# Two staging buffers for each kind of value block, statistics a quad further ahead, and the transposed rows copied by ScalarE

### Which function is being tuned?

```python
def attention_layer(x, w_qkv, w_dw, temperature, w_proj):      # x is [8, 192, 128, 128]
    qkv = einsum('bchw,oc->bohw', x, w_qkv)                    # 1x1 convolution, 192 -> 576
    qkv = conv3x3_depthwise(qkv, w_dw)                         # one 3x3 filter per channel
    q, k, v = split(qkv, 3)                                    # each [b, 4 heads, 48, 128*128]
    attn = softmax(l2norm(q) @ l2norm(k).T * temperature)      # 48x48 per head
    return w_proj @ (attn @ v)                                 # 1x1 convolution, 192 -> 192

x = x + attention_layer(group_norm(x), ...)                    # 32 groups
x = x + conv_1x(group_norm(x), ...)                            # a kernel of 1x255 columns, per channel
```

### What was edited?

Each kind of value block gets a second buffer: even quads keep buffers 3 and 4, odd quads use buffers 0 and 1, which hold Q/K rows in the other stage. Each buffer has its own semaphore for landed stores. `copy_transposed` moves from VectorE to ScalarE. The last value quad's statistics, the sums over them and the first normalised quad of the next image move one tile earlier, so that each of the last four value tiles makes one Q/K quad of the next image (before: none, one, one, two). TensorE opens the Gram banks just ahead of the first Gram tile, and no longer at the start of the image. The loads for the attention matrix now also wait for the stores of the first six value quads.

```diff
-        y_stored = [sem(f"y_stored{t}") for t in range(NB)]
+        y_stored = [sem(f"y_stored{t}") for t in range(NQ)]
+        yv_stored = [[sem(f"yv_stored{t}_{odd}") for odd in range(2)] for t in range(NV)]
...
+        def v_unit(n, t, bank, odd, pairs):
+            return n, t, bank, t - NQ if odd else t, yv_stored[t - NQ][odd], pairs
...
         def ahead_units(it, s):
-            made = {(MAIN, 0): (), (MAIN, 1): (0,), (MAIN + 1, 0): (1,), (MAIN + 1, 1): (2, 3)}[it, s]
-            return [(n, t, V_SET[(t + 1) % 3]) for n in made for t in range(NQ)]
+            n = (it - MAIN) * 2 + s
+            return [q_unit(n, t, V_SET[(t + 1) % 3]) for t in range(NQ)]
...
             def y_high(b, slot):
-                for n, t, bank in slot:
+                for n, t, bank, buf, stored, done in slot:
                     m = BLOCKS[t][1] - BLOCKS[t][0]
-                    act.wait_ge(y_stored[t], 16 + (b * LOADS + n) * 16)
+                    act.wait_ge(stored, 16 + (b * (LOADS if t < NQ else LOADS // 2) + done) * 16)
                     act.wait_ge(y_full, unit(b, n, t) + 1)
-                    nc.scalar.activation(ystage[0:m, t, :, 0, 1:1 + W], rows(bank[0:m, :]), ACT.Copy).then_inc(y_hi, 1)
+                    nc.scalar.activation(ystage[0:m, buf, :, 0, 1:1 + W], rows(bank[0:m, :]), ACT.Copy).then_inc(y_hi, 1)
...
+            def copy_transposed(b, it, s, rp):
+                act.wait_ge(t_full, 1 + (b * TILES + it * 2 + s) * PAIRS_T + rp + 1)
+                nc.scalar.activation(vt[:, 2 * rp:2 * rp + 2, :].rearrange("p r c -> p (r c)"),
+                                     misc[0][:, :].bitcast(f16)[:, 0:6 * P], ACT.Copy).then_inc(t_copied, 1)
+
+            def between_copies(b, it, s, owner, units):
+                for rp in range(2):
+                    copy_transposed(b, it, s, rp)
+                    y_high(owner, units[rp:rp + 1])
+
             def values(b, it, s, first=False):
+                if not first:
+                    copy_transposed(b, *before(it, s), 2)
                 for q in range(BANKS_V):
                     value_high(b, it, s, q)
                     if not first:
                         z_pair(b, *before(it, s), q)
...
                 pointwise(b, q_slot(it, 1, late))
+                if opening:
+                    pe.wait_ge(y_split, 3 + unit(b, EARLY_Q, 0))
+                    settled(pe)
+                    gram_edge(True)
                 gram_tile(b, it, 0, TOUT)
...
             def image(b, first, ahead):
                 pe.wait_ge(z_copied, 2 + b * (H // 2))
                 pe.wait_ge(z_split, PAIRS_T + b * (H // 2))
-                pe.wait_ge(y_split, 3 + unit(b, EARLY_Q, 0))
                 settled(pe)
-                gram_edge(True)
...
-            def copy_transposed(b, it, s, rp):
-                dve.wait_ge(t_full, 1 + (b * TILES + it * 2 + s) * PAIRS_T + rp + 1)
-                nc.vector.tensor_copy(vt[:, 2 * rp:2 * rp + 2, :].rearrange("p r c -> p (r c)"),
-                                      misc[0][:, :].bitcast(f16)[:, 0:6 * P]).then_inc(t_copied, 1)
...
+                values_stored(b, EARLY_V // 2, EARLY_V // 2)
                 sp.wait_ge(gram_closed, b + 1)
                 sp.dma_start(select.rearrange("p h i m -> p (h i m)"), select_in).then_inc(attn_loaded, 16)
```

More of the change, by code:

```diff
@@ L41 @@
 PER = 3
-EARLY_Q, EARLY_V, EARLY_S = 4, 6, 5
+EARLY_Q, EARLY_V = 4, 6
 MAIN = ITERS - 2
@@ L399, in store_y @@
             def store_y(b, slot):
-                for n, t, _ in slot:
+                for n, t, _, buf, stored, _ in slot:
                     c0, c1 = BLOCKS[t]
@@ L451, in q_refill @@
                 elif late and ahead:
-                    for n in early(it, i):
-                        after_stats(b + 1, n)
-                        load(b + 1, quad((0, 0), n + 2), 2)
+                    n = (it - MAIN) * PER + i
+                    after_stats(b + 1, n)
+                    load(b + 1, quad((0, 0), n + 2), 2)
             def v_refill(b, u, i):
-                after_stats(b + 1, quad(u, EARLY_S + i)[0])
-                if isinstance(turn(u), int) and turn(u) == MAIN - 1 and i > 0:
-                    load(b + 1, quad((0, 0), i - 1), 3)
+                after_stats(b + 1, quad(u, 2 * PER + i)[0])
+                if isinstance(turn(u), int) and turn(u) == MAIN - 1:
+                    load(b + 1, quad((0, 0), i), 3)
                 else:
-                    load(b + 1, quad(u, EARLY_S + 2 + i), 2)
+                    load(b + 1, quad(u, 2 * PER + 2 + i), 2)
             def q_turn(b, u, late, ahead):
@@ L509, in v_late @@
                         store_y(b + 1, ahead_units(it, s))
-                        for n in ahead_quads(it, s):
-                            after_norm(b + 1, n)
-                            load(b + 1, quad((0, 0), n + 2), 3)
+                        refill_norm(b + 1, (it - MAIN) * 2 + s + 1)
             def image(b, ahead):
@@ L557, in _, with clear_borders @@
             nc.gpsimd.memset(ones[:, :], 1.0).then_inc(pads_zero, 1)
-            def clear_borders(blocks):
+            def clear_borders(first, end):
                 for side in (0, WP - 1):
-                    nc.gpsimd.memset(ystage[:, 0:blocks].rearrange("p t r s w -> p (t r s) w")[:, :, side:side + 1], 0.0)\
+                    nc.gpsimd.memset(ystage[:, first:end].rearrange("p t r s w -> p (t r s) w")[:, :, side:side + 1], 0.0)\
                         .then_inc(borders, 1)
@@ L707, in q_turn @@
                 tile_high(b, it, 1, range(0, BANKS_T))
+                if late and it == MAIN:
+                    for t in range(NV):
+                        act.wait_ge(y_stored[t], 16 + (b + 1) * LOADS * 16)
+                        settled(act)
                 step(b, q_slot(it, 2, late), b, q_norm(u, 2, late))
+            def copy_transposed(b, it, s, rp):
[6 more added lines that the diff above has]
+                    y_high(owner, units[rp:rp + 1])
             def values(b, it, s, first=False):
+                if not first:
+                    copy_transposed(b, *before(it, s), 2)
                 for q in range(BANKS_V):
@@ L714, in values, with v_main @@
                         z_pair(b, *before(it, s), q)
-            def v_main(b, u, first=False):
+            def v_main(b, u, ahead, first=False):
                 it = turn(u)
-                for s in range(2):
[L719 to L737, removed]
-                        if ahead:
[L739 to L745, removed]
@@ new lines, in v_main @@
+                last = ahead and isinstance(it, int) and it == MAIN - 1
+                values(b, it, 0, first)
+                if first:
+                    act.wait_ge(borders, 4 * (b + 1))
+                    settled(act)
+                units = v_units(u, 0)
+                between_copies(b, it, 0, b, units)
+                y_high(b, units[2:])
+                units = v_units(u, 1)
+                if last:
+                    copy_transposed(b, *before(it, 1), 2)
+                    value_high(b, it, 1, 0)
+                    z_pair(b, *before(it, 1), 0)
+                    value_high(b, it, 1, 1)
+                    root(b * 2 + 2, GROUPS + 2)
+                    z_pair(b, *before(it, 1), 1)
+                    value_high(b, it, 1, 2)
+                    z_pair(b, *before(it, 1), 2)
+                    y_high(b, units)
+                    copy_transposed(b, it, 1, 0)
+                    copy_transposed(b, it, 1, 1)
+                    normalise_hi(b + 1, quad((0, 0), 0))
+                else:
+                    values(b, it, 1)
+                    between_copies(b, it, 1, b, units)
+                    y_high(b, units[2:])
@@ new lines, in v_late @@
+            def v_late(b, u, ahead):
+                it = turn(u)
+                if ahead and it == MAIN:
+                    act.wait_ge(borders, 4 * (b + 1) + 2)
+                    settled(act)
+                    for t in range(NV):
+                        act.wait_ge(yv_stored[t][1], 16 + (b + 1) * (LOADS // 2) * 16)
+                        settled(act)
+                for s in range(2):
+                    values(b, it, s)
+                    units = ahead_units(it, s) if ahead else []
+                    norm = quad((0, 0), (it - MAIN) * 2 + s + 1)
+                    for rp in range(2):
+                        copy_transposed(b, it, s, rp)
+                        y_high(b + 1, units[rp:rp + 1])
+                        if ahead:
+                            normalise_hi(b + 1, norm, range(rp, rp + 1))
+                    if it == ITERS - 1 and s:
+                        copy_transposed(b, it, s, 2)
+                        z_pair(b, it, s, 0)
+                    if ahead:
+                        normalise_hi(b + 1, norm, range(2, 3))
+                    y_high(b + 1, units[2:])
@@ L772, in _ @@
             for n in range(EARLY_Q):
-                step(0, [(n, t, V_SET[t]) for t in range(NQ)], 0, quad((0, 0), n + 1))
```

(67 more changed lines are left out.)

195 lines of the change are left out of this document (94 added, 101 removed).

### What does the profiler show before the change?

The page is one execution under the profiler, slowest core; times in us unless marked ns, Lnnn a source line. Parts: engine busy times, 40 slices in busy tenths (PEclk is TensorE's granted clock), DMA queues, the critical chain, the costliest instruction groups (busy, mean ns, idle before and its releaser), DMA issues. The chain is left out here.

```text
span 6580.9 us, 224675 instructions
## 1 busy us (share of the span) xinstructions
PE 5770.6 (88%) x87058; PEld 4843.9 (74%) x87058; DVE 3797.0 (58%) x7960; ACT 2935.6 (45%) x6260; POOL 1667.5 (25%) x1682
## 2 busy tenths in 40 slices
PE   1898889988998899888998899889988899977787
PEld 0787778777886778777877788677877787867777
DVE  6555565556555655556555665565555654555665
ACT  0443344334443444334433444344433443457777
POOL 7002520054004500252005400450025201631111
PEclk9999999999999999999999999999999999989998
DMA  6785679666885688567966698568856795569998
GB/s 149 198 217 159 178 191 217 172 173 180 214 212 148 174 206 216 160 182 187 217 176 173 183 220 205 160 169 208 221 155 183 194 218 144 157 194 296 296 303 262
DMA packets 1067181, 1294.28 MB, mean 197 GB/s; under 512 B 109616, under 2 KB 875776, under 8 KB 1036032
## 3 DMA queue, kind: packets, MB, share of 16 engines
q1 hardware_dynamic: 1041152, 1187.92, 67.8%
q0 software_dynamic: 25600, 100.67, 5.3%
HBM read 774.16 MB, written 514.22 MB: 196 GB/s over the span
## 5 line engine op out<-in xcount | busy, mean ns | idle before, releaser
L804 PE MATMUL bank<-bands,space 128*128 128x96 f16 x57024 | 2632.2, 208 | 244.7 <-DVE rows_sp L1135 182.4
L804 PEld LDWEIGHTS bank<-bands,space 128*128 128x128 f16 x57024 | 2544.2, 99 | 353.5 <-DVE rows_sp L1135 202.7
L1116 DVE TENSOR_TENSOR space<-bank,space 128x512 f16<-128x512 f32 (+1 forms) x1280 | 881.1, 689 | 1323.9 <-ACT space L649 1323.2
L649 ACT ACTIVATE space<-bank 128x512 f16<-128x512 f32 (+1 forms) x1280 | 767.7, 600 | 1579.2 <-DMA yv_scratch<-space 756.1
L1130 DVE TENSOR_TENSOR rows_sp<-bank,rows_sp 128x384 f16<-128x384 f32 x1056 | 572.5, 556 | 699.5 <-ACT rows_sp L665 687.5
L665 ACT ACTIVATE rows_sp<-bank 128x384 f16<-128x384 f32 x1056 | 511.1, 491 | 993.4 <-PE bank L804 989.3
L794 PE MATMUL bank<-xa_hi,w 128*128 (+3 forms) x2560 | 774.7, 384 | 62.2 <-issue 29.9
L602 POOL MEMSET space<- 128x384 f32 x8 | 3.3, 418 | 3119.9 <-DVE m L1199 3119.9
L794 PE MATMUL bank<-xb,w 128*128 (+3 forms) x2560 | 766.2, 381 | 0.0
L593 POOL TENSOR_TENSOR sq<-space 128x384 f32<-128x384 f32 x512 | 423.6, 827 | 1059.8 <-ACT space L683 1012.6
L1476 ACT ACTIVATE mixed_out<-bank,shift,t_sd 128x128 f32<-128x128 f32 x1536 | 556.0, 475 | 176.9 <-PE bank L1458 115.5
(11 more groups left out here) (149 smaller groups left out, 8029.7 us busy)
## 6 DMA issues: line engine op xcount, KB each, us to landing
space<-y_scratch SPq DMA_DIRECT2D x176, 1560.0 KB, 7.6
y_scratch<-space SPq DMA_DIRECT2D x768, 260.0 KB, 8.7
space<-yv_scratch SPq DMA_DIRECT2D x176, 780.0 KB, 4.5
stage<-in_x SPq DMA_DIRECT2D x480, 256.0 KB, 4.7
zin<-z_scratch SPq DMA_DIRECT2D x64, 1536.0 KB, 7.7
out<-mixed_out POOLq DMA_DIRECT2D x64, 1536.0 KB, 9.0
z_scratch<-space SPq DMA_DIRECT2D x168, 576.0 KB, 5.0
stage<-in_x SPq DMA_DIRECT2D x736, 128.0 KB, 5.0
```

The source lines that it names most:

```text
L649: nc.scalar.activation(ystage[0:m, t, :, 0, 1:1 + W], rows(bank[0:m, :]), ACT.Copy).then_inc(y_hi, 1)
L804: last = nc.tensor.matmul(bank[:, i * BAND:(i + 1) * BAND], tile[:, g_in + i, y_low, dx:dx + W], bands[:, w_low, g_band + i, dx, :], start ...
L1116: nc.vector.tensor_tensor(ystage[0:m, t, :, 1, 1:1 + W], rows(bank[0:m, :]), ystage[0:m, t, :, 0, 1:1 + W], ALU.subtract).then_inc(y_split, 1)
```

### How fast was the old version?

| | before |
|---|---|
| median of 3 executions | 6570.9 us (6563.69 to 6587.17) |
| the profiled execution | 6582.62 us, span 6580.9 us |
| TensorE matmul busy | 5770.6 us (88%) |
| VectorE busy | 3797.0 us (58%) |
| ScalarE busy | 2935.6 us (45%) |
| GpSimd busy | 1667.5 us (25%) |
| granted TensorE clock, mean | 0.963 of full speed |
| value stage of the second image, 1287 to 1620 us: TensorE busy | 287.61 of 333.00 us |
| the stage before it, 900 to 1287 us: TensorE busy | 369.28 of 387.00 us |

### What happened to the run time?

Run time went down by 2.7%.

The kernel after takes 6396.09 us (6384.98 to 6400.59, four executions) beside 6568.5 us (6563.69 to 6587.17) for the kernel before. The ratio is 0.973, with a 95% interval of 0.9707 to 0.9753: 172 us less. The profiled execution has a span of 6396.5 us, 184 us under that of before.

The account below looks back on a forecast made before the run. TensorE was taken to bound the first layer, so only its idle time could be won. Terms of 165 + 40 + 20 + 10 - 25 gave 210 us less: 6361 us, 6300 to 6450 in 8 cases of 10.

Parts of the forecast that it names:

- the largest term: Value stage: with two buffers ScalarE's store wait goes, and nearly all TensorE's 182.4 us low-part wait; 165 us counted.
- the 25 us of costs that were named: ScalarE's ordered list and TensorE's clock: 15 us off for splits late behind a copy, 10 us for a slightly lower clock.
- Spreading the quads at the image's end: Image's end: even quads and later Gram banks remove the pile of six blocks; 40 of 67.6 us counted.
- The attention stage: Its first transposition no longer waits for a store-delayed value block: 20 of 34.5 us, select loads taking the rest back.
- The copies: TensorE's waits for transposed copies: 10 of 41.0 us won, as the copy itself gets slower, an estimated 0.8 us on ScalarE.
- late splits: ScalarE's ordered list: splits coming late behind a copy, 15 us taken off the gain.
- The clock: TensorE, denser, would run at a slightly lower clock: 10 us taken off the gain.
- The stronger rival: Copies lengthen ScalarE's list; TensorE waits as before, 0.3 us more per tile: 53 us more, about 6624; slower by over 0.3%: 0.04.

### Why was the prediction right, and where it missed?

The prediction was 6361 us (6300 to 6450), 210 us less; measured were 6396 us, 172 less. The direction, the range and the mechanism of the largest term held, the balance of terms did not: a cost of 82 us was left out, and without it the change gains 255 us, 45 more than forecast. The two errors have opposite signs, so it is in part luck that the total came within 38 us of the forecast.

**The main cause: ScalarE no longer waits for the store of the same buffer.** This was the first and largest term, and it holds. With everything else of the change kept and the second buffer taken away, the kernel took 6674.7 us instead of 6396.1, so the buffers are worth 279 us on top of the rest; with the copies on VectorE and a short TensorE loop they are worth 254.5 us (6533.3 to 6278.8 us). Both include what the new schedule loses without them. What they are worth by themselves is seen in the first 16 of the 22 value tiles, which make the same blocks in the old schedule and the new one. Over the eight images these tiles took 1817.8 us before, and with two buffers and the short loop 1598.6 us with the copies on ScalarE and 1598.5 with them on VectorE, on a second chip: 219 us from the second buffer (TensorE's loop was short before, too). In the first image TensorE was busy in 205 of 230 us before, and in all of 199 us after. With one buffer and the copies on ScalarE that stretch took 231.3 us, as before (231.0). ScalarE's 756.1 us of waiting for value stores in front of the high parts went (23.8 us in seven waits in front of a copy are still put down to them), and, over the whole run, TensorE's wait for the low part of the value taps went from 182.4 to 28.3 us, 154 us where 165 were forecast.

**The missed step: the costs were put at 25 us and named only ScalarE's list and the clock.** The change also doubled the body of TensorE's loop over the value stage, from two tiles to four. It was to be seen in the full diff (the cut one leaves these lines out) and was not priced. In the second to seventh image this body was loaded again while it ran: instruction loads rose from 266 to 423 packets, TensorE stood about 5 us at 11 of the 16 returns of the loop, and in the 6 us behind one such gap the granted clock was 0.64, so that 36 taps took 3.06 us instead of 1.69. With TensorE's loop put back to one turn alone the kernel took 6313.7 us, 82 us less than with the change as it was made. That is the size of the missed term. Without it the change gains 255 us (6568.5 to 6313.7) where 210 were forecast: the 25 us of costs that were named did not show, and the gains, forecast at 235 us, were sized about 20 us too small.

The Trainium skill, in "Runtime: NRT & Kernel Launch", section "Instruction fetch mechanics", says that a taken branch whose target lies outside the current window of two pages, of 256 instructions each, has to wait until the target's page is fetched. For the body of four tiles the trace agrees in kind in the second image: a gap of 4.95 us at the return of the loop, with the loads beside it. For the body of two tiles, about 830 instructions and so more than two pages as well, it does not: there the longest wait for issue in front of the taps was 1.4 us, with one packet of queue 8 in 100 us. The same section of the Trainium skill puts what TensorE holds at 2,048 instructions; by that figure a body of about 1,670 recorded instructions would fit, and in the first image it did (two packets in 100 us), but in the second it did not (15 packets in 100 us).

**Spreading the quads at the image's end: 40 us forecast, about 21 seen in the waits.** The 67.6 us in front of the Gram banks went, and 47 us of waiting for the first tile of Q/K rows came in their place; the load has to land either way. The last four tiles of the value stage, where the quads were spread, took 36 us less over the eight images (350.2 to 314.2), the two ahead of them 3 us more (239.4 to 242.1); with the short loop it was 30 less and 9 more. By itself the new schedule was a loss: with one buffer, the copies on VectorE and the short loop it took 1.0105 of the kernel before, and TensorE waited 159.2 us for the statistics, which now come a tile earlier, instead of 101.7 with two buffers. With one buffer and the copies on ScalarE those two tiles took 298.7 us over the eight images, 59 more than before. So the schedule needs the second buffer. Two buffers with the old schedule were not run.

**The attention stage: 20 us forecast, 15 seen** (34.5 to 19.4 us). The select loads, now behind one more store, took nothing visible: TensorE's wait in front of the matmuls that need them, put down to issue, stayed at about 3.4 us per image.

**The copies: 10 us forecast for the waits in front of the transpositions, 35 seen** (41.0 to 21.9 us for the copies, 31.8 to 15.5 us for the low part). The copy took 0.81 us on ScalarE, as estimated from the 512- and 384-wide ones, against 0.56 on VectorE. ScalarE's ordered list carried it at no loss that the runs show, and the 15 us forecast for late splits did not come: in the four images free of gaps in both kernels the value stage took 272.2 us in the mean with the copies on ScalarE and 275.4 us with them on VectorE, on one chip. When only the copies were moved back the kernel got 25 us faster, which looks like the opposite, but there the loading struck 3 returns of the loop instead of 11.

**The clock: 10 us of cost forecast, none found.** The mean granted clock went from 0.963 to 0.964, and to 0.969 with the short loop; in the 199 us of the first image in which TensorE did not pause it was 1.00. TensorE's busy time for the same matmuls fell by 39 us, but 14 us of that fell in the second layer, which the change does not touch and where the granted clock was 0.90 in the one execution and 0.93 in the other:

```profile
5825.00:6581.00 756.00, 577.85 (x7701) 556.61 (x7698) 445.91 (x1576) 558.34 (x1540) 94.84 (x69) 0.90 0.91 284
...
5649.00:6396.00 747.00, 563.81 (x7702) 542.75 (x7700) 445.22 (x1575) 555.67 (x1541) 95.09 (x70) 0.93 0.91 287
```

The first of these lines is the kernel before, the second the kernel after (stretch, its us, busy us and instructions of each engine, PEclk, DMA share, GB/s).

The sum of what the waits show: 154 + 21 + 15 + 35 + 8 (Q/K splits) = 233 us won, 80 us lost to issue in front of the taps, and 39 us less busy time: 192 us, against 184 between the two profiled spans. The 14 us of the second layer are in it and are not the change's.

**The stronger rival,** that ScalarE's list would grow so far that TensorE waits as before, did not come true with two buffers. With one buffer the kernel took 1.0147 of the time of before, and TensorE's wait for the low part was 177.3 us, near the 182.4 of before. But the copies are not what made it slower: the first 16 tiles of the first image, free of gaps, took 231.3 us with them on ScalarE and 231.0 before. The loss lies in the gaps of the long loop and in the two tiles where the statistics now stand.

What stays open is why the loading strikes some images and not others. All images from the second to the seventh run the same instructions, and with the copies on VectorE it struck three of them, each at one of its two returns, with the copies on ScalarE all six; the kernel before with the doubled loop was struck in two of eight (6608.7 us, 36 more). The length of the body makes it possible; what decides in the single image was not isolated. The place of the code in the program cannot decide it alone, since the same code was struck in some images and not in others.

### What carries over to other kernels?

An engine that executes its list in order turns one wait for a store into lateness of all that stands behind it. So price such a wait by what follows it in the list, not by the engine's busy share (ScalarE was busy 45% and still held TensorE up), and give the buffer a second copy. Work that is moved ahead in such a list, as the statistics were here, may need that second buffer to pay at all. And read a diff for the length of each engine's loops: a body made longer only to keep step with the others' indices cost 82 of some 255 us here, and the profile shows it as waits for "issue" that recur at the loop's period, next to a rise in instruction packets.

### What did the runs show of the hardware?

- A loop body of about 1,670 TensorE instructions was kept in the first image and loaded again in later ones, at about 5 us for each return that was struck; with a body of half that length 100 us of the same stage showed none to two load packets. The same code was struck at some returns only: with the long body at 11, 8, 3 and 4 of 16 in four kernels.
- In the last 4 us of such a gap and in the 6 us behind it the granted clock was 0.68 and 0.64, and 36 taps took 3.06 us instead of 1.69.
- In 199 us of value tiles without a wait TensorE was busy all the time, with a granted clock of 1.00.
- Two chips gave the same kernel 6572.45 and 6465.72 us. The stores of 260 KB of Q/K rows landed in a median of 8.7 us in the kernel before on the first chip and of 6.4 us in both profiled kernels on the second, while value stages that do not wait for stores came out alike (274.4 to 276.4 and 274.8 to 276.2 us).
